# Two shared PSUM banks for the K/V projection, and scale sums kept in columns

### What is the reference?

```python
def _quant_weight(w):
    scale = jnp.mean(jnp.abs(w)) + EPS
    wq = jnp.clip(jnp.round(w / scale), -1.0, 1.0)
    return (wq, scale)
...
q = (x @ wq).reshape(b, t, H, HD)
k = (x @ wk).reshape(b, t, HKV, HD)
v = (x @ wv).reshape(b, t, HKV, HD)
...
gate = jax.nn.silu(_qlinear(x, w_gate))
up = _qlinear(x, w_up)
return _qlinear(gate * up, w_down)
...
x = x + _L0_attn_ref(_layernorm(x, axis=-1), L0_attn_wq, L0_attn_wk, L0_attn_wv, L0_attn_wo)
x = x + _L0_ffn_ref(_layernorm(x, axis=-1), L0_ffn_w_gate, L0_ffn_w_up, L0_ffn_w_down)
```

### What does the change do?

`pa_ps` becomes two banks, which are the first two of now six score banks. K groups alternate between them, and the V group takes one by the token tile's parity. A wait of TensorE for the attention step's last VectorE updates goes ahead of each chunk. The absolute sums no longer go through `lnsc[:, 3:4]` and a VectorE addition per tile: ScalarE writes each into its own column of `wacc`, and three reductions at the end sum the columns.

```diff
+    wacc = ctx.enter_context(nc.sbuf_tensor("wacc", [128, 384], F32))
...
             s_wab[slot].wait(SE)
-            if i >= 1:
-                SE.wait_ge(vc2.h, sp_state["vmarks"][i - 1])
-            sc2.inc(SE.activation(sl, sl, AF.Abs, accum_out=lnsc[:, 3:4]))
+            sc2.inc(SE.activation(sl, sl, AF.Abs, accum_out=wacc[:, i:i + 1]))
             sp_state["marks"].append(sc2.n)
-            sc2.wait(VE)
-            vc2.inc(VE.tensor_tensor(asum[:, wi:wi + 1], asum[:, wi:wi + 1],
-                                     lnsc[:, 3:4], op=OP.add))
-            sp_state["vmarks"].append(vc2.n)
...
         base = (0 if phase == 0 else ASTEPS) + step
+        TE.wait_ge(vc2.h, vc2.n)
...
             for g in range(KVH):
-                bi = 0
+                bi = g % 2
                 pa_free[bi].wait(TE)
...
-            bi = 0
+            bi = tt % 2
             pa_free[bi].wait(TE)
...
-                 for i in range(5)]
+                 for i in range(6)]
...
-        pa_ps = [aps_ctx.enter_context(nc.psum_tensor(f"pa{phase}_0", [128, 512], F32))]
+        pa_ps = [sc_ps[0], sc_ps[1]]
...
     sc2.wait(VE)
+    for wi in range(3):
+        VE.reduce_sum(asum[:, wi:wi + 1], wacc[:, wi * 128:(wi + 1) * 128], axis=AX)
+    VE.drain()
```

### What does the profiler show before the change?

The page is one execution under the profiler, slowest core; times in us unless marked ns, Lnnn a source line. Parts: engine busy times, 40 slices in busy tenths (PEclk is TensorE's granted clock), DMA queues, the critical chain, the costliest instruction groups (busy, mean ns, idle before and its releaser), DMA issues.

```text
span 11183.1 us, 125953 instructions; the slowest of 8 cores (11065.3 to 11183.1 us)
## 1 busy us (share of the span) xinstructions
PE 5299.0 (47%) x41089; PEld 3111.9 (28%) x41089; DVE 4833.5 (43%) x11007; ACT 2371.0 (21%) x5306; POOL 0.4 (0%) x5
## 2 busy tenths in 40 slices
PE   4653453626663536373544536270444444421565
PEld 1332332412232324242433324120222111111222
DVE  3271634441236344361616254427334443368443
ACT  2132424331213243332414242310000000000000
POOL 0000000000000000000000000000000000000000
PEclk9896877868778778676868778675777776665888
DMA  2102112022211120202011110122222222222333
GB/s 83 44 13 68 42 35 65 5 61 90 65 34 40 37 65 13 68 9 72 24 57 44 33 61 9 61 83 65 78 75 80 83 85 76 79 72 68 98 103 101
DMA packets 241112, 654.64 MB, mean 59 GB/s; under 512 B 26976, under 2 KB 27488, under 8 KB 228192
## 3 DMA queue, kind: packets, MB, share of 16 engines
q1 hardware_dynamic: 185184, 445.24, 12.8%
q10 hardware_dynamic: 55296, 201.35, 6.0%
HBM read 596.15 MB, written 50.33 MB: 58 GB/s over the span
## 4 chain that ended last, share of the span: by engine, by line
DMA 27%; PE 27%; DVE 25%; DVEq 9%; issue 7%; ACT 5%; ACTq 0%; SPq 0%; PEldq 0%; POOLq 0%
DVEq L489 6%; PE fps L962 4%; DMA wabs<-wdT 4%; DMA wabs<-wgT 4%; PE fps L977 4%; DMA wabs<-wuT 4%; DVE cmx L488 4%; DMA f32a<-wgT 3%; DMA f32a<-wuT 3%; DMA f32a<-wdT 3%; PE pa L394 2%; PE pa L398 2%; PE pa L396 2%; PE pa L413 2%; PE pa L417 2%
## 5 line engine op out<-in xcount | busy, mean ns | idle before, releaser
L962 PE MATMUL fps<-wgq,xqfm 128*128 128x512 bf16 x2048 | 491.2, 406 | 1156.2 <-DVE wuq L948 1156.2
L577 PE MATMUL sc<-v_h,pt_hl 128*128 128x128 bf16 x3072 | 576.9, 224 | 749.9 <-ACT p_f L508 658.9
L172 PE MATMUL pt<-ident_s,ln_h 128*128 128x128 bf16 x768 | 97.1, 306 | 1735.3 <-ACT ln_h L157 1735.3
L394 PE MATMUL pa<-lnf_h,wk_h 128*128 128x128 bf16 x3072 | 628.3, 241 | 199.3 <-DVEq L407 132.9
L274 DVE TENSOR_TENSOR asum<-asum,lnsc 128x1 f32<-128x1 f32 x384 | 61.2, 159 | 1395.4 <-ACT wabs L271 1395.4
L271 ACT ACTIVATE wabs<-wabs 128x1024 f32<-128x1024 f32 x384 | 405.5, 1056 | 1097.4 <-DMA wabs<-wdT 362.2
L396 PE MATMUL pa<-lnf_l,wk_h 128*128 128x128 bf16 x3072 | 629.6, 242 | 0.0
L398 PE MATMUL pa<-lnf_h,wk_l 128*128 128x128 bf16 x3072 | 628.4, 241 | 0.0
L1119 PE MATMUL dps<-bf_wd,hqfm 128*128 128x512 bf16 x2048 | 483.7, 386 | 290.4 <-DVE bf_wd L1109 228.9
L577 PEld LDWEIGHTS sc<-v_h,pt_hl 128*128 128x128 bf16 x3072 | 306.2, 100 | 1109.5 <-issue 1109.5
L962 PEld LDWEIGHTS fps<-wgq,xqfm 128*128 128x128 bf16 x2048 | 210.2, 103 | 1437.0 <-issue 1253.7
(11 more groups left out here) (156 smaller groups left out, 12013.3 us busy)
## 6 DMA issues: line engine op xcount, KB each, us to landing
wabs<-wgT ACTq DMA_DIRECT2D x128, 512.0 KB, 3.7
wabs<-wuT ACTq DMA_DIRECT2D x128, 512.0 KB, 3.7
wabs<-wdT ACTq DMA_DIRECT2D x128, 512.0 KB, 3.8
f32a<-wgT SPq DMA_DIRECT2D x256, 256.0 KB, 2.7
f32a<-wuT SPq DMA_DIRECT2D x256, 256.0 KB, 2.7
f32a<-wdT SPq DMA_DIRECT2D x256, 256.0 KB, 3.1
x_sb<-x_kv SPq DMA_DIRECT2D x48, 1024.0 KB, 4.8
wof<-wo SPq DMA_DIRECT2D x64, 512.0 KB, 3.8
```

The lines of the kernel that those rows point to most:

```text
L394: TE.matmul(pa_ps[bi][:, :128], wk_h[:, wcol], lnf_h[:, lncol], start=(k == 0), stop=False)
L577: TE.matmul(sc_ps[b][:, :128], pth, vh, start=(k == 0), stop=False)
L962: last = TE.matmul(pb[:, :], xqfm[:, k * NTOK + tt * 128: k * NTOK + (tt + 1) * 128], wgq[:, k * 512:(k + 1) * 512], start=(k == 0), stop= ...
```

### How fast was the old version?

| what | value |
| --- | --- |
| time, median of 2 runs | 11139.76 us (11100.16 to 11179.36) |
| the profiled execution's own time | 11185.07 us |
| its span, slowest core | 11183.1 us |
| spans of the 8 cores | 11065.3 to 11183.1 us |
| TensorE matmul busy | 5299.0 us (47%) |
| VectorE busy | 4833.5 us (43%) |
| ScalarE busy | 2371.0 us (21%) |
| chain that ended last | DMA 27%, TensorE 27%, VectorE 25%, VectorE's queue 9% |
| mean granted TensorE clock | 0.769 (cores 0 to 3), 0.752 (cores 4 to 7) |

### Did it help?

Run time went down by 2.0%.

| what | before | after |
| --- | --- | --- |
| time, median | 11169.14 us (10 runs) | 10953.8 us (11 runs) |
| the profiled execution's own time | 11185.07 us | 10993.74 us |
| its span, slowest core | 11183.1 us | 10992.0 us |
| TensorE matmul busy | 5299.0 us | 5287.1 us |
| VectorE busy | 4833.5 us | 4772.0 us |

The ratio is 0.9804, with a 95% interval of 0.9776 to 0.9832. In time that is about 219 us less (188 to 250; the two medians alone differ by 215 us). The forecast was 225 us less. The interval holds 0.98, so on which side of 2% the gain lies stays open.

The account below looks back on a forecast made before the run. The prediction took engines running one after another at the K/V projection and its seam with the scale tiles as the limit. Savings of 155 + 34 + 36 = 225 us took 11140 to 10915 us, range 10830 to 11010.

Parts of the forecast that it names:

- The forecast for the seams: Between K/V projection groups, two banks remove 155 us of TensorE waits and hide 34 us of matmul tails.
- 0.2 us of tail: At each of 168 projection seams, about 0.2 us of the last matmul's tail is hidden too, 34 us more.
- It all arrived in the end time: All projection-seam savings lie on the path, since the next tile's layer norm is queued behind V's eviction.
- the sums: Scale tiles keep their pace; VectorE's statistics of the next chunk move ahead, 3.6 us at 10 seams, 36 us.
- The sixth score bank: In attention it brings nothing: scores never waited for a bank, only 12 times for V.
- The three reductions at the end: Summing the columns at the kernel's end costs under 1 us by estimate.
- The slower rival: Closed-up K groups keep 0.11 us per matmul: 360 us more, about 11275 us; chance of over 2% slower 0.03.

Follow-up runs that it names:

- the first four experiments: Banks alone; sums alone; kernel after with one projection bank; kernel after with V always in the first bank: 0.9837, 0.9948, 0.9953, 0.9765 of the kernel before.

### Why was the prediction right, and which term was too small?

**The main cause.** K and V are projected in groups of 48 matmuls that accumulate in one PSUM bank. With a single bank, TensorE stood still after each group until ScalarE had copied the result and VectorE had subtracted it. With two banks in turn the next group starts at once: K groups came 2.68 us apart instead of 3.76. With the change to the banks alone the kernel took 0.9837 of its time before (0.9809 to 0.9864), about 180 us less, where the whole change gained 219 us. The kernel after with only the alternation taken away fell back to 0.9953 of the time before.

**The forecast for the seams was right in mechanism and size.** It took 155 us of idle time from the table of waits and added 0.2 us per seam for the last matmul's tail, 189 us for 168 seams. Measured: 1.08 us times 168 = 181 us, and about 180 us (150 to 211) off the kernel's time with the banks alone. The idle time that the profile gives (132.9 us / 144 = 0.92 us) understates a seam by 0.16 us, because a matmul's tail counts as busy time though the next one would have run under it. The forecast's 0.2 us of tail came from rows of a tile's first K group, at a granted clock of 0.50 (0.31 us long, the next 0.11 us later); the seams lie where the clock was 1.00, with matmuls of 0.22 us about 0.055 us apart, and there the tail is 0.16 us. One part of the forecast could be tested the other way: V, which takes the first bank in even token tiles and the second in odd ones, was to gain in even tiles only, since the fourth K group has just used the second. Putting V always in the first bank brought the odd tiles from 25.59 to 24.51 us and the kernel to 0.9765.

**It all arrived in the end time**, as forecast. The next tile's layer norm stands behind V's eviction in the order of the program, so nothing else could fill the seams, and no later stage gave it back: attention took 2236.8 us with the banks alone and 2236.0 us with the sums alone. The Trainium skill's page "PSUM — Partial Sum Buffer" (section "Summary: rules for kernel authors") says to use a different bank when PSUM is read while matmuls run. The page means it as a guard against two engines meeting in one bank, which no run here tests; what these runs add is the price in time of one bank that is guarded by waits, 1.08 us per handover.

**The term that was too small: the sums.** The forecast said that the scale tiles keep their pace and that only the layer norm's statistics move ahead, 3.6 us at 10 seams. The second half held: from the last sum to the first K matmul it is 3.31 us less at each of 10 seams, 33 us. The first half failed. ScalarE's wait for VectorE's addition was nearly always met long before, but it is an instruction in ScalarE's queue between the transfer's landing and the sum. Landing to sum took 138 ns with it and 83 ns without. With nothing but an always-met wait put back, it was 138 ns again. Those 55 ns on 384 tiles are 21 us, and about 7 us more were real waiting. So by the traces the sums brought 33 + 28 = 61 us instead of 36; with the sums alone the kernel took 0.9948 (0.9926 to 0.9971), about 57 us.

**The sixth score bank brought nothing**, as forecast: attention steps took 2235.6 us with it and 2236.0 us without, both with one projection bank. The three reductions at the end took 0.7 us, where under 1 us was forecast.

**The slower rival did not come about.** It was that the groups that now follow each other at once keep the pace of the lower granted clock, 0.11 us per matmul, to their end. They ran at a granted clock of 1.00 in 313 of 384 token tiles (48 on each of 8 cores) and at 0.81 for part or all of the other 71; none ran at 0.50.

**The sum.** 181 + 61 = 242 us, where 219 us (188 to 250) was measured, and the product of the two parts' ratios, 0.9837 x 0.9948 = 0.9786, lies in the interval of the whole (0.9776 to 0.9832). That the forecast of 225 us came so near is in part luck: one term was 8 us too large and the other 25 us too small, and the whole came out some 20 us under its parts, a difference that the intervals do not resolve. In absolute time the forecast was 10915 us and 10953.8 us was measured, mostly because the forecast started from a time before of 11140 us (2 runs), where ten runs gave 11169.14 us.

### What carries over to other kernels?

Where an accumulator is emptied by a chain over two engines and every group of matmuls meets the same bank, price the seam from the spacing of the evictions, not from the idle time alone, and look for a bank that another stage leaves unused: here two score banks serve the projection, for one wait per chunk that cost nothing that showed. Choose for each group the bank that was left longest ago; alternation by a fixed parity left 24 seams open. A wait that is always met is not free when it stands between a transfer's landing and the work on a chain that nothing else covers.

### What did the runs show that was not expected?

- A granted clock of 0.81, between TensorE's two levels of 1.2 and 2.4 GHz. In the profile before, cores 4 to 7 ran about 990 to 1220 us of the first 7500 us at it, and cores 0 to 3 none; in the profile after, cores 0 to 3 had 1190 to 1240 us, cores 4 and 5 about 245 us, and cores 6 and 7 none. A token tile at it took 29.0 us instead of 24.4 to 25.6 us, with K groups 3.16 us apart instead of 2.68. The Trainium skill's page "TensorE: Matmul & The Clock Gate" (section "Part 1: The HAM clock gate", under "Seeing it yourself") names such a third state, 13/16 of the clock, and says that it takes a whole die. The level agrees with the 0.81 of these records; in the profile after, the cores of one die differ. In both profiles the half of the cores with most of it ended 77 to 79 us after the other half, so it decided which core was the slowest. What brings it on in one run and not in another was not tried.
- Where and when a kernel runs moves its time more than the smaller part of the change: the kernel before took 11169.14 us in the runs of the result and 11024.83 us on the chip of the first four experiments. Transfers of the scale tiles took about 3.7 us from issue to landing in the profiles of the former and about 3.57 us in those of the latter, which is why stage times were compared within one chip.
- An instruction that only waits, on a count reached long before, cost ScalarE 55 ns on each of 384 tiles.
